# The last two expert tiles are joined to the two sums on the chip, and the sums are read back, added and stored in three parts

## The edit

Only the first 35 tiles are added in DRAM. For the tiles 35 and 36 VectorE makes a 0/1 matrix from slot to token (`ohT`, 128 slots x 576 tokens, from 576 more columns of constants), and TensorE multiplies it with the scaled tile, both tiles into the same three PSUM banks, behind the skipped loop. SyncE reads `acc` back when its last add has landed, then `out`; VectorE adds the two in three parts, then adds the PSUM part to each, and SyncE stores each part. The joining DMA in DRAM is gone. Four semaphores, not eight, now count the gathers, and the semaphores of the skipped loop are replaced by those of the main loop.

```diff
+LAST = 2
+ADDED = TILES - LAST
 ...
 block.sync:
+            sp.wait_ge(out_init, 16)
+            sp.wait_ge(added[1], 16 * adds(1))
+            sp.dma_start(h2[:], acc_v).then_inc(ld_acc, 16)
+            sp.wait_ge(added[0], 16 * adds(0))
+            sp.wait_ge(sums_done, 1)
+            sp.dma_start(h1[:], out_v).then_inc(ld_out, 16)
+            for b in range(NT // 2):
+                sp.wait_ge(final_ready, b + 1)
+                sp.dma_start(out_v[:, 2 * b:2 * b + 2], un[:, 2 * b:2 * b + 2]).then_inc(stored, 16)
             sp.wait_ge(spare_zero, 32)
-            sp.wait_ge(merged, 16)
+            sp.wait_ge(stored, 16 * (NT // 2))
 ...
 block.tensor, behind the loop:
+            for k in range(LAST):
+                pe.wait_ge(ohT_ready, k + 1)
+                pe.wait_ge(y_ready, ADDED + k + 1)
+                for t in range(NT):
+                    last = mm(PS[0:TP, t // 2, (t % 2) * D:(t % 2 + 1) * D], ohT[:, k, t * TP:(t + 1) * TP], y_s[:, (ADDED + k) % RING],
+                              k == 0 and t % 2 == 0, k == LAST - 1, skip_group_check=True)
+                    if k == LAST - 1 and t % 2 == 1:
+                        last.then_inc(last_mm, 1)
 ...
 block.gpsimd:
-                if s >= 1:
+                if 1 <= s <= ADDED:
                     output_add(s - 1)
-            output_add(TILES - 1)
 ...
-            for k in range(2):
-                pool.wait_ge(added[k], 16 * adds(k))
-            pool.dma_start(out[0:N].rearrange("n d -> (n d)").rearrange("(a b) -> a b", a=64),
-                           acc[0:N].rearrange("n d -> (n d)").rearrange("(a b) -> a b", a=64), accum_op=ALU.add, max_dma_last_dim=6912).then_inc(merged, 16)
+            pool.sem_inc(sums_done, 1)
 ...
 block.vector, in group_slots:
+                for s in range(max(ADDED, g * GROUP), g * GROUP + n):
+                    j, k = s - g * GROUP, s - ADDED
+                    dve.tensor_tensor(last_idx[:, k:k + 1], f[:, j:j + 1, 0], calc[:, j:j + 1], ALU.add).then_inc(last_ready, 1)
+                    dve.wait_ge(last_ready, k + 1)
+                    dve.tensor_scalar(ohT[:, k], cst[:, CC_NUM:CC_NUM + N], last_idx[:, k:k + 1], None, ALU.is_equal).then_inc(ohT_ready, 1)
 ...
 block.vector, behind the loop:
+            dve.wait_ge(ld_acc, 16)
+            dve.wait_ge(ld_out, 16)
+            for b in range(NT // 2):
+                dve.tensor_tensor(h2[:, 2 * b:2 * b + 2], h1[:, 2 * b:2 * b + 2], h2[:, 2 * b:2 * b + 2], ALU.add).then_inc(sum_ready, 1)
+            for b in range(NT // 2):
+                dve.wait_ge(sum_ready, b + 1)
+                dve.wait_ge(last_mm, b + 1)
+                dve.tensor_tensor(un[:, 2 * b:2 * b + 2], PS[0:TP, b, 0:2 * D].rearrange("p (t d) -> p t d", t=2), h2[:, 2 * b:2 * b + 2],
+                                  ALU.add).then_inc(final_ready, 1)
```

More of the change, by code:

```diff
@@ L49 @@
 XRING = 8
+XSEMS = 4
 AHEAD = 4
@@ L84 @@
 CC_SEL = CC_SPARE + 2
-CC_N = CC_SEL + GROUP * NSEL
+CC_NUM = CC_SEL + GROUP * NSEL
+CC_N = CC_NUM + N
 GC_G, GC_B, GC_CNT = 0, NKC * NSH, 2 * NKC * NSH
@@ L231, in build_program @@
         fs = region([GROUP * CAP // 2]).bitcast(BF16)
+        last_idx = region([LAST])
+        ohT = region([LAST, N])
         ring_x = region([NSLOT - RING, WCOLS])
@@ L276, in build_program @@
         ld_ring = [sem(f"ld_ring{r}") for r in range(NSLOT)]
-        ld_xg = [sem(f"ld_xg{r}") for r in range(XRING)]
+        ld_xg = [sem(f"ld_xg{r}") for r in range(XSEMS)]
         spare_zero, xn_stored, out_init = sem("spare_zero"), sem("xn_stored"), sem("out_init")
@@ L310, in build_program @@
         added = [sem(f"added{k}") for k in range(2)]
[L311 to L315, removed]
+        acc_zero, sums_done, ld_acc, ld_out = sem("acc_zero"), sem("sums_done"), sem("ld_acc"), sem("ld_out")
+        last_ready, ohT_ready, last_mm, sum_ready, final_ready, stored = (
+            sem("last_ready"), sem("ohT_ready"), sem("last_mm"), sem("sum_ready"), sem("final_ready"), sem("stored"))
+        x_added, x_turns = sem("x_added"), sem("x_turns")
         def follower(engine, own):
@@ L343, in adds, with turn, loads @@
         def adds(k):
-            return (TILES + 1 - k) // 2
-        def turn(i, q):
-            return i * OVER + (q + 1 - OVER)
+            return (ADDED + 1 - k) // 2
+        def turn(i, q, past):
+            return i * OVER + (past + q + 1 - OVER)
+        def loads(ring):
+            return (TILES + ring - 1) // ring
         def over_count(engine):
@@ L426, in _ @@
                     for q in range(OVER):
-                        over_weights(i, q, 0, x_ring)
-                        sp.wait_ge(x_w2, turn(i, q))
+                        over_weights(i, q, 0, ld_ring[0])
+                        sp.wait_ge(w2_done, turn(i, q, TILES))
                         sp.sem_inc(x_turns, 1)
+            sp.wait_ge(out_init, 16)
[7 more added lines that the diff above has]
+                sp.dma_start(out_v[:, 2 * b:2 * b + 2], un[:, 2 * b:2 * b + 2]).then_inc(stored, 16)
             sp.wait_ge(spare_zero, 32)
-            sp.wait_ge(merged, 16)
+            sp.wait_ge(stored, 16 * (NT // 2))
         @block.tensor
@@ L702, in tokens @@
                     pe.wait_ge(xgT_ready, s)
-                pe.wait_ge(ld_xg[s % XRING], 16 * (s // XRING + 1))
+                pe.wait_ge(ld_xg[s % XSEMS], 16 * (s // XSEMS + 1))
                 token_transposes(PS[:, 6], xg[:, s % XRING]).then_inc(xgT_mm, 1)
@@ L781, in _ @@
                     for q in range(OVER):
[L782 to L792, removed]
+                        pe.wait_ge(ofacts_ready, turn(i, q, OVER))
+                        pe.wait_ge(oh_ready, turn(i, q, TILES))
+                        facts_rows(lambda t: ofacts[:, t, 0:GROUP], 0, 1).then_inc(facts_mm, 1)
@@ new lines, in _ @@
+                        pe.wait_ge(fs_ready, turn(i, q, GROUPS))
+                        slot_facts(1).then_inc(slot_mm, 1)
+                        pe.wait_ge(ld_xg[0], i * (16 * OVER) + 16 * (loads(XSEMS) + q + 1 - OVER))
+                        token_transposes(PS[:, 6], xg[:, 0]).then_inc(xgT_mm, 1)
+                        pe.wait_ge(xgT_ready, turn(i, q, TILES))
+                        pe.wait_ge(ld_ring[0], i * (16 * OVER) + 16 * (loads(NSLOT) + q + 1 - OVER))
+                        hidden_of(0, 0, h_mm)
@@ L793, in _ @@
+                        pe.wait_ge(gelu_done, i * (NMC * OVER) + NMC * (TILES + q + 1 - OVER))
                         for m in range(NMC):
                             last = mm(PS[:, 4, 0:D], hT[:, 0, m], w2_rows(0, m), m == 0, m == NMC - 1)
-                        last.then_inc(x_w2, 1)
-                        pe.wait_ge(x_y, turn(i, q))
+                        last.then_inc(w2_done, 1)
+                        pe.wait_ge(y_ready, turn(i, q, TILES))
+            for k in range(LAST):
[6 more added lines that the diff above has]
+                        last.then_inc(last_mm, 1)
@@ L981, in _ @@
                         e = over_expert(i, q)
-                        act.wait_ge(x_facts_mm, turn(i, q))
-                        act.copy(fs[:, 0:CAP], PS[:, 7, 0:CAP]).then_inc(x_fs, 1)
-                        act.wait_ge(x_h_mm, i * (2 * OVER) + 2 * (q + 1 - OVER))
+                        act.wait_ge(facts_mm, turn(i, q, GROUPS))
+                        act.copy(fs[:, 0:CAP], PS[:, 7, 0:CAP]).then_inc(fs_ready, 1)
+                        act.wait_ge(h_mm, i * (2 * OVER) + 2 * (TILES + q + 1 - OVER))
                         for m in range(NMC):
-                            gelu(0, 0, m, over_bias(e, m), x_gelu)
-                        act.wait_ge(x_w2, turn(i, q))
+                            gelu(0, 0, m, over_bias(e, m), gelu_done)
+                        act.wait_ge(w2_done, turn(i, q, TILES))
                         act.sem_inc(x_turns, 1)
@@ L1075, in token_rows @@
                 pool.wait_ge(idx_ready, s + 1 if s < GROUP else GROUP + s // GROUP)
-                if s >= XRING:
-                    pool.wait_ge(xgT_mm, s - XRING + 1)
-                gather(xg[:, s % XRING], s, ld_xg[s % XRING])
+                if s >= XSEMS:
+                    pool.wait_ge(xgT_mm, s - XSEMS + 1)
+                gather(xg[:, s % XRING], s, ld_xg[s % XSEMS])
             def output_add(s):
@@ L1104, in _ @@
                     for q in range(OVER):
[L1105 to L1108, removed]
+                        pool.wait_ge(idx_ready, turn(i, q, GROUP + GROUPS - 1))
+                        gather(xg[:, 0], TILES, ld_xg[0])
+                        pool.wait_ge(y_ready, turn(i, q, TILES))
+                        add(y_s[:, 1], TILES, 0, x_added)
                         pool.wait_ge(x_added, i * (16 * OVER) + 16 * (q + 1 - OVER))
-            for k in range(2):
-                pool.wait_ge(added[k], 16 * adds(k))
-            pool.dma_start(out[0:N].rearrange("n d -> (n d)").rearrange("(a b) -> a b", a=64),
```

(24 more changed lines are left out.)

## The program it belongs to

```
def _L0_ffn_ref(x, Wg, bg, Wge, bge, W1, b1, W2, b2):
    xf = x.reshape(-1, D)                                  # 576 x 192
    comb = _combine_weights(xf, Wg, bg, Wge, bge)          # 576 x 32, 4 nonzero in a row
    h = jax.nn.gelu(jnp.einsum('nd,edm->nem', xf, W1) + b1, approximate=False)
    y = jnp.einsum('nem,emd->ned', h, W2) + b2
    out = jnp.einsum('ne,ned->nd', comb, y)
...
h = h + _L0_attn_ref(_layernorm(h), ...)
h = h + _L0_ffn_ref(_layernorm(h), ...)
```

## Where the time went without the edit

| what | us |
|---|---|
| measured time, median of 3 | 435.29 |
| the profiled execution's own time | 435.68 |
| its span in the profile | 433.4 |
| TensorE busy in the span | 368.8 (85%) |
| VectorE busy | 263.6 (61%) |
| GpSimd busy | 224.5 (52%) |
| ScalarE busy | 187.2 (43%) |
| last product of TensorE ends | 419.9 |
| span after that | 13.5 |

### One profiled run, no edit

The page is one execution under the profiler, slowest core; times in us unless marked ns, Lnnn a source line. Parts: engine busy times, 40 slices in busy tenths (PEclk is TensorE's granted clock), DMA queues, the critical chain, the costliest instruction groups (busy, mean ns, idle before and its releaser), DMA issues.

```text
span 433.4 us, 6861 instructions
## 1 busy us (share of the span) xinstructions
PE 368.8 (85%) x2522; PEld 324.2 (75%) x2522; DVE 263.6 (61%) x430; ACT 187.2 (43%) x424; POOL 224.5 (52%) x154
## 2 busy tenths in 40 slices
PE   2797398187899999999656999999999999999970
PEld 2686265185789898989444789998989999899970
DVE  2697863999999899899469554633433434322110
ACT  4790035643776767862011234333433443343320
POOL 3792600955676667575102146656656655554440
PEclk9989589555799999999955699999999999999995
DMA  7870002101143434436991259999999999994223
GB/s 223 284 260 4 1 0 61 53 0 54 57 158 119 160 120 155 158 117 235 416 338 52 59 179 285 298 267 294 303 283 287 291 302 275 280 310 98 29 30 51
DMA packets 20325, 75.24 MB, mean 174 GB/s; under 512 B 3029, under 2 KB 10514, under 8 KB 15338
## 3 DMA queue, kind: packets, MB, share of 16 engines
q1 hardware_dynamic: 13106, 67.05, 43.4%
q0 software_dynamic: 7184, 7.72, 11.2%
HBM read 69.46 MB, written 5.74 MB: 174 GB/s over the span
## 4 chain that ended last, share of the span: by engine, by line
PE 75%; DVE 14%; DMA 3%; issue 3%; ACT 2%; POOL 1%; POOLq 1%; SPq 1%; DVEq 0%
PE PS L438 71%; DMA work<-in_w_sh 3%; PE PS L696 2%; DVE work L1260 1%; DVE work L1264 1%; DVE un L1199 1%; DVE work L1265 1%; PE PS L697 1%; DVE work L1257 1%; DVE PS L1146 1%; DVE st L1189 1%; DVE work L1376 1%; DVE PS L1276 1%; PE PS L483 1%; POOL st L1011 1%
## 5 line engine op out<-in xcount | busy, mean ns | idle before, releaser
L941 ACT ACTIVATE work<-PS,par 128x128 f32<-128x128 f32 x222 | 61.2, 375 | 116.5 <-PE PS L438 116.5
L438 PE MATMUL PS<-ring,work 72*128 72x144 f32 (+3 forms) x672 | 105.5, 313 | 2.4 <-DVE work L1282 1.3
L438 PEld LDWEIGHTS PS<-ring,work 72*128 72x128 f32 (+1 forms) x672 | 99.5, 202 | 7.7 <-ACT work L916 3.3
L438 PE MATMUL PS<-work 128*128 128x128 f32 (+4 forms) x732 | 103.3, 314 | 1.2 <-ACT work L916 1.2
L438 PEld LDWEIGHTS PS<-work 128*128 128x128 f32 (+2 forms) x732 | 94.1, 191 | 6.9 <-issue 2.9
L341 POOL TENSOR_TENSOR work<-work 128x1152 f32<-128x1152 f32 (+1 forms) x24 | 62.8, 2617 | 41.9 <-DVE work L1282 41.7
L1066 POOL DMA_INDIRECT work<-xn,idx x37 | 42.0, 1134 | 54.7 <-DVE idx L1427 24.3
L1276 DVE TENSOR_TENSOR_SCAN PS<-work,PS 128x1152 f32<-128x1152 f32 x24 | 61.5, 2561 | 6.1 <-PE PS L438 3.4
L1458 DVE COPY work<-PS 128x256 f32<-128x256 f32 x37 | 15.7, 424 | 72.2 <-PE PS L697 72.2
L438 PE MATMUL PS<-work,cst 128*128 128x288 f32 x192 | 51.0, 410 | 0.0
L438 PE MATMUL PS<-work,ring 128*128 128x128 f32 (+1 forms) x480 | 49.7, 290 | 0.4 <-DVE work L1458 0.4
(11 more groups left out here) (163 smaller groups left out, 332.6 us busy)
## 6 DMA issues: line engine op xcount, KB each, us to landing
ring<-in_wx SPq DMA_DIRECT2D x20, 1152.0 KB, 7.9
work<-in_wx SPq DMA_DIRECT2D x17, 1152.0 KB, 8.3
work<-bc SPq DMA_DIRECT2D x24, 576.0 KB, 3.7
work<-in_w_sh SPq DMA_DIRECT2D x2, 1215.0 KB
work<-in_x_t SPq DMA_DIRECT2D x2, 729.0 KB
work<-in_w_sh SPq DMA_DIRECT2D x1, 810.0 KB
work<-xn,idx POOLq DMA_INDIRECT x37, 5.8
win_s<-in_w_in SPq DMA_DIRECT2D x1, 576.0 KB
```

The lines of the kernel that those rows point to most:

```text
L438: return pe.matmul(o, a, b, start=start, stop=stop, **k)
L941: act.activation(hT[:, k, m], PS[:, 2 * b + m % 2, (m // 2) * CAP:(m // 2 + 1) * CAP], ACT.Gelu, bias=bias).then_inc(done, 1)
```

## A guess before measuring

TensorE bounds the loop; the non-overlapping end decides. Last add 418.8, read 3.7, additions 2.7, store 3.0 and handovers land at 428.5, 1.5 us before 430.0, with the 3.4 us close fixed: 433.6 us, range 431.6 to 435.4.

## Measured

The edit cost 0.86% of the run time.

The changed kernel takes 439.86 us (median of 5 runs, 438.21 to 440.57) where the kernel before took 436.24 (median of 5, 434.38 to 436.54): ratio 1.0086, 95% interval 1.0055 to 1.0118. The profiled execution is the quickest of the five, 438.21 us with a span of 436.2. It is 2.5 us longer than the profiled one of the kernel before (435.68), while the medians differ by 3.6 us; what the profiles show bears on the former.

The account below looks back on a forecast made before the run.

Parts of the forecast that it names:

- should not end the wait: End: matrix products of the last two tiles, released at about 420.3 us, run beside the read-back and delay nothing.
- The read-back: End, after the last add lands at 418.8 us: reading `out` back, 432 KB, takes 3.7 us, to 422.5.
- the way to a slower kernel: End: read of 6.5 us and last store of 4.6 give landing 432.6, time 437.9 us; chance of slower 0.08.
- The close: After the last landing: the span closes 3.4 us behind it, taken as fixed.
- The additions: End, after the read of `out`: six VectorE additions of a third each, 0.45 us apiece, 2.7 us together, to 425.2.
- the stores: End, after the additions: the last store, a third of 432 KB, takes 3.0 us and lands at 428.2.
- The handovers: End: three handovers between engines at some 0.1 to 0.2 us move the last landing from 428.2 to 428.5 us.
- the new chain: End: last add lands at 418.8 us, then read-back, additions and store land at 428.5, 1.5 us before today's 430.0.
- the expert loop itself is left as it is: Up to the last expert product: TensorE sets the pace and the change leaves that loop as it is.

## Review

### Why the prediction was wrong

**The main cause.** The forecast was 433.6 us; its sum, 1.5 us off the time before, gives 433.8. In it the products that add the two last tiles to their tokens were released when the last tile is scaled, ran beside the read-back of the two sums and were to end no wait. But they stand in program order behind a loop that is skipped, and TensorE's sequencer was held for 5.38 us at one jump over that loop's body. The tile was ready at 420.92 us, the products started at 426.65 and ended at 432.77, while the sums they are added to were complete at 426.42. Shortening the skipped body to a fifth (it never runs with these inputs), with nothing else changed, brought that jump to 0.38 us and the kernel from 0.9% slower than before to 1.2% faster (ratio 0.9876, 0.9828 to 0.9925); moving the products ahead of the loop gave 0.9941 (0.9909 to 0.9973). The step that failed is that the products "should not end the wait": the forecast put nothing down for the skipped loop ahead of them, and the trace of the kernel before had the row that says otherwise, a skip of 3.36 us on TensorE where its rows of busy time show nothing.

Why the jump is long: with as many passes and branches it took 3.34 to 5.38 us over five tiles' code and 0.37 to 0.38 over one tile's, and its end goes with a block on a DMA queue of the kind instruction. In each of the four profiled kernels with the long body a block of 16 KB moves on that queue during the long skip, and the skip ends 1.35 us after it; with the short body no such block moves during the skip. In the changed kernel the block began 2.8 us after the jump, when nearly all packets of the read-back had started (557 of 592), and 1.0 us after it in the other three; that accounts for most of the step from 3.36 to 5.38 us. The pages count 22 blocks on this queue in each kernel with the long body and 21 in each with the short one. That the jump waits for its block is my reading of these times; no run has the long body without the block.

**The clock.** The products were also slow, 6.10 us for the 24 against 4.11 with the short jump. In windows of the changed kernel (us; PE, PEld, DVE, ACT and POOL busy; granted TensorE clock; DMA share; GB/s):

```profile
416.00:420.50 4.50, 4.46 (x32) 4.04 (x28) 0.42 (x2) 1.66 (x6) 0.98 (x1) 1.00 0.61 114
420.50:426.60 6.10, 0.00 (x0) 0.00 (x0) 1.91 (x4) 0.00 (x0) 0.00 (x0) 0.78 0.26 72
426.60:429.00 2.40, 2.35 (x8) 2.12 (x9) 0.00 (x0) 0.00 (x0) 0.00 (x0) 0.50 0.00 0
429.00:432.80 3.80, 3.75 (x18) 3.25 (x16) 1.11 (x2) 0.00 (x0) 0.00 (x0) 0.78 0.00 0
```

The granted clock was 1.00 until TensorE fell idle, and 0.50 when it began again 6.2 us later; over the products it was 0.67 on average (426.60 to 432.80 us). With the short jump, where TensorE was idle for 1.2 us, it was 1.00 throughout. So the jump cost about 5.0 us of start (5.73 us from ready tile to first product against 0.73) and 2.0 us of clock; together the 7.0 us by which the tails, from the last scaling to the end of the span, differ (15.7 and 8.7 us).

**The read-back** of `out` was priced at 3.7 us like a store of the same size and took 5.4 in the changed kernel, but 3.9 to 4.0 where the jump was short, 4.0 where it began after most of the read-back (421.42 us, the read landing at 421.95), and 3.6 in the read-back alone, where it was over before the read. Doing the read-back alone, with all adds in DRAM as before, left the time unchanged (1.0001, 0.9969 to 1.0033). The size was about right; the 1.4 us on top were seen only where the long jump overlapped the transfer, and they did not set the time, since the sums were ready before the products began. So the way to a slower kernel that the forecast named, a read of 6.5 us and a last store of 4.6, is not the one that came; the 6.5 us was the author's estimate, and no run shows it.

**The close** of 3.4 us behind the last landing was taken as fixed. It was not: it was GpSimd's drain (its last step, at the end of the program) after issuing the joining DMA, 7.75 us from 425.4 to 433.2. In the changed kernel GpSimd ends earlier and has drained by 423.4, and the close behind SyncE's stores is 0.8 us (SyncE's wait for the stores ended at 435.4, the span at 436.2). This term went in favour of the change by 2.6 us.

**The additions** were a little dearer than priced, 1.49 us for three in place of 1.35, and **the stores** cheaper, 2.0 to 2.2 us for a third in place of 3.0. The handovers were priced at 0.1 to 0.2 us each, for which the forecast names no row. From the landing of the read to the first addition 0.5 us pass in the four kernels with the products (0.1 in the read-back alone), from the last product to its addition 0.09 (changed kernel, 432.77 to 432.86), and from an addition to the issue of its store 0.03.

So the idea of the forecast, that the new chain starts about 6 us earlier (the last add is issued at 415.43, not at 421.15) and ends earlier, was right for the chain it followed: with the jump out of the way the span ends at 427.9 us against 433.4. For that chain the forecast was even too cautious: it saw 1.5 us to gain, and the medians with the short jump show 5.4 (430.43, against 435.86 for the kernel before measured beside it), mostly by the close (0.8 us in place of 3.4 in the changed kernel) and the cheaper stores (2.0 in place of 3.0). The forecast followed the wrong chain, since the one through TensorE's sequencer was longer. That the expert loop itself is left as it is held: from the first scaled tile to the last it took 167.4 us before and 167.5 after.

### What to carry to other kernels

Before work is put behind a loop that is normally skipped, look up the branch rows of that engine's sequencer: here they had a skip of 3.36 us that was not in its busy time, and since TensorE ended its work there it was on no path until something was placed behind it. Put late work ahead of such a loop (here ratio 0.9941), or keep the skipped body short (0.9876), where it was 1.0086 with neither. And ask what closes a span after the last landing: here it was GpSimd's drain of 7.75 us, which began when GpSimd had issued the last transfer. It no longer closed the span once SyncE issued the last transfers and GpSimd's program ended earlier.

### What the runs showed that was not expected

- TensorE's long skip was 3.34 to 3.76 us in the kernels where the read of `out` was not under way or nearly through, and 5.38 us in the changed kernel, where that read was under way for almost the whole of it; the read took 5.4 us in place of 4.0. The block of 16 KB on the instruction queue came 1.8 us later there (2.8 us after the start of the skip, and 1.0 in the others). That the two stood side by side was seen in one profile; no run shows which of them, if either, held up the other.
- With the products ahead of the loop but the jump still long, the slowest store took 3.9 us to land, and at most 2.1 with the products ahead and the jump short. In the first a block of 16 KB on the instruction queue moved while that store was under way, in the second none. With the short jump alone one moved in the last 0.6 us of the read of `out` (from 421.07 us on), which took 4.0 us, as much as in the kernel with the products ahead, where it met none. The ratio to the kernel before moved from 0.9941 to 0.9883, with intervals that overlap.
- GpSimd's drain, counted from the end of its own program, took 7.7 us in the two profiled kernels that end with the joining DMA and 5.9 to 6.1 us in the others; it ends the span only when GpSimd ends late.
